# Filler matmuls of constants, wider matmuls and a new order of work in a six-layer decoder kernel

### What is the reference?

```python
x = _layernorm(x + attn(x, ...))                      # causal self-attention
x = _layernorm(x + xattn(x, ctx, ctx, mask, ...))     # cross-attention
x = _layernorm(x + ffn(x, k0, k1, k2, ...))           # +-1 weights, 512>1024>1024>256
# performer: 16 heads of 16, 64 features each
q_prime = relu(einsum('bhtd,hdm->bhtm', q, proj))
k_prime = relu(einsum('bhtd,hdm->bhtm', k, proj))
kv_cumsum = cumsum(einsum('bhtm,bhtd->bhtmd', k_prime, v), axis=2)
context = einsum('bhtm,bhtmd->bhtd', q_prime, kv_cumsum)
norm = einsum('bhtm,bhtm->bht', q_prime, cumsum(k_prime, axis=2))
x = _layernorm(x + (context / (norm + 1e-6)) @ Wout.T + bout)
# mLSTM: 8 heads of 32, q = x, k = v = ctx
D = exp(Dtilde - max_d)                                # decay from the gates, causal
Ctilde = einsum('bhid,bhjd->bhij', q, k) * D / TAU
Htilde = einsum('bhij,bhjd->bhid', Ctilde, v) / (maximum(abs(sum(Ctilde)), exp(-max_d)) + 1e-6)
x = _layernorm(x + groupnorm(Htilde))
# quantised feed-forward with a convolution of 3 taps along the tokens
h = silu(conv(bit_linear(x, w1)))
x = _layernorm(x + bit_linear(h, w2))                  # activations rounded to 8 bits per token
```

### Which lines change?

A new function, `keep_clock`, issues n matmuls of two constants (identb, bar_upper; 128x512 bf16) into a bank that is free and that the next real matmuls overwrite with start=True. It is called in the performer (5 matmuls in the first group of heads, 11 in the second), ahead of the mLSTM's column matmuls (6, in the last batch 12), and in the last batch also ahead of the mLSTM's transposes (8, behind the output projection's read), of the quantised layer's transposes (8), of the transposes of the row maxima (8), and in the down projection of its first tile (4, and 2 before each of its 8 steps). The performer's state matmuls take 68 columns in place of 34, and those of the mLSTM's output 66 in place of 33 (only the last head or pair keeps the old width): the extra columns are overwritten by the next head's matmul, or lie where nothing is read. The tables of times are replaced, so that the order of issue changes on all engines.

```diff
+        def keep_clock(u, n):
+
+            pe.wait_ge(*u.free)
+            for _ in range(n):
+                nc.tensor.matmul(u.bank[:, :], identb[:, :], bar_upper[:, :, :].rearrange("p a b -> p (a b)"), start=True, stop=True)
...
                 for kind, made, src in (("fq", "q", p_qT), ("fk", "k", p_kT)):
                     yield f"perf.{kind}.{c}"
                     four = [fb["perf", b, c, kind, j] for j in range(PAIRS)]
+                    if c > 0:
+                        keep_clock(four[0], 3)
...
                 yield f"perf.ft.{c}"
                 four = [fb["perf", b, c, "ft", j] for j in range(PAIRS)]
+                keep_clock(four[0], 2)
...
                 yield f"perf.state.{c}"
                 u = fb["perf", b, c, "state"]
-                pe.wait_ge(*u.free)
+                keep_clock(u, 3)
...
+                values_ = p_v1[:, :, :, :].rearrange("p t a b -> p t (a b)")
                 for t in range(1, NT):
                     for j in range(PAIRS):
                         h, o = c * HALF + 2 * j, (t - 1) * WIDTH + j * 2 * PV1
-                        ins = nc.tensor.matmul(u.bank[:, o:o + 2 * PV1], kfs[:, t - 1, j * P:(j + 1) * P],
-                                               p_v1[:, t - 1, h:h + 2, :].rearrange("p a b -> p (a b)"), start=True, stop=True)
+                        more = 4 if h + 4 <= PH else 2
+                        ins = nc.tensor.matmul(u.bank[:, o:o + more * PV1], kfs[:, t - 1, j * P:(j + 1) * P],
+                                               values_[:, t - 1, h * PV1:(h + more) * PV1], start=True, stop=True)
...
                 yield f"mlstm.xT{p}"
+                if p == 0 and b == B - 1:
+                    pe.wait_ge(*fb["perf", b, "out", 1].read)
+                    keep_clock(bb["mlstm", b, "xT", 0], 8)
...
             u = bb["mlstm", b, "cols"]
-            pe.wait_ge(*u.free)
+            pe.wait_ge(*gates_final.at(b))
+            keep_clock(u, 12 if b == B - 1 else 6)
             pe.wait_ge(*diagonals.at(b))
...
+                values_ = l_v1[:, t, :, :].rearrange("p a b -> p (a b)")
                 for h in range(LH):
-                    ins = nc.tensor.matmul(u.bank[:, h * LV1:(h + 1) * LV1], cT[:, h, t * P:(t + 1) * P], l_v1[:, t, h, :],
-                                           start=True, stop=True)
+                    more = 2 if h < LH - 1 else 1
+                    ins = nc.tensor.matmul(u.bank[:, h * LV1:(h + more) * LV1], cT[:, h, t * P:(t + 1) * P],
+                                           values_[:, h * LV1:(h + more) * LV1], start=True, stop=True)
...
                 yield f"quant.turn{p}"
                 u = bb["quant", b, "turn", p]
+                if p == 0 and b == B - 1:
+                    pe.wait_ge(*back.normed_v.at(b, back.plain[1, 0]))
+                    keep_clock(u, 8)
...
             u = bb["quant", b, "topT"]
+            if b == B - 1:
+                pe.wait_ge(*convolved.at(b, NF - 2))
+                keep_clock(u, 8)
...
                 u = bb["quant", b, "down", t]
                 pe.wait_ge(*u.free)
+                if t == 0 and b == B - 1:
+                    pe.wait_ge(*magic_added.at(b, 1))
+                    keep_clock(u, 4)
                 for k in range(NF):
+                    if t == 0 and b == B - 1:
+                        keep_clock(bb["quant", b, "down", 1], 2)
                     pe.wait_ge(*q2_made.at(b, k))
```

Of the tables, a few of the changed rows (name, then the times for TensorE, VectorE, ScalarE and GpSimd):

```diff
-    ("cross.q1", 465, None, 318, 251),
+    ("cross.q1", 450, None, 318, 76),
-    ("sign.b0", 635, 842, 727, None),
+    ("sign.b0", 615, 751, 757, None),
-    ("perf.score1.0", 1206, 1278, 1274, None),
+    ("perf.score1.0", 1401, 1278, 1279, None),
-    ("perf.den0.0", 1206, None, None, None),
+    ("perf.den0.0", 1401, None, None, None),
-    ("perf.num0.1", 1597, None, None, None),
+    ("perf.num0.1", 1534, None, None, None),
-    ("perf.out0", 1677, 2094, None, None),
+    ("perf.out0", 1562, 1734, None, None),
-    ("mlstm.xT0", 56, None, 75, -359),
+    ("mlstm.xT0", -29, None, 115, -554),
-PERIOD, LATER = 4004, 160
+PERIOD, LATER = 3914, 160
```

More of the change, by code:

```diff
@@ new lines @@
+    ("self.score2", -21, 142, 148, None),
+    ("self.cv0", -21, 142, None, None),
+    ("self.product0", -21, 142, 148, None),
+    ("self.score3", -21, 142, 148, None),
+    ("self.cv1", -21, 142, None, None),
+    ("self.product1", -21, 142, 148, None),
+    ("self.score4", -21, 242, 187, None),
+    ("self.product2", -21, 242, 187, None),
+    ("self.score5", -21, 242, 232, None),
+    ("self.product3", -21, 242, 232, None),
+    ("cross.q1", 450, None, 318, 76),
+    ("self.rstd0", None, None, None, 76),
@@ new lines @@
+    ("self.rstd1", None, None, None, 76),
+    ("cross.in_rstd0", None, None, None, 76),
+    ("cross.rstd0", None, None, None, 76),
+    ("cross.in_rstd1", None, None, None, 76),
+    ("cross.xT0", 114, None, 276, None),
+    ("self.stats0", None, 142, None, None),
+    ("cross.q0", 227, None, 276, None),
+    ("self.norm0", None, 242, 232, None),
+    ("self.stats1", None, 242, None, None),
+    ("self.norm1", None, 263, 276, None),
+    ("cross.bar0", None, 263, None, None),
+    ("cross.bar1", None, 275, None, None),
@@ new lines @@
+    ("cross.bar2", None, 275, None, None),
+    ("cross.bar3", None, 278, None, None),
+    ("cross.xT1", 308, 342, None, None),
+    ("cross.score0", 450, 342, 318, None),
+    ("cross.score1", 450, 356, 364, None),
+    ("cross.score2", 450, 380, 452, None),
+    ("cross.product0", 450, 380, 452, None),
+    ("cross.score3", 450, 411, 452, None),
+    ("cross.product1", 450, 411, 452, None),
+    ("cross.in_stats0", None, 411, None, None),
+    ("cross.score4", 450, 491, 452, None),
+    ("cross.product2", 450, 491, 452, None),
@@ new lines @@
+    ("cross.score5", 450, 491, 452, None),
+    ("cross.product3", 450, 491, 452, None),
+    ("cross.in_norm0", None, 491, None, None),
+    ("cross.add0", None, 491, None, None),
+    ("cross.stats0", None, 491, None, None),
+    ("cross.in_stats1", None, 491, None, None),
+    ("cross.in_norm1", None, 491, None, None),
+    ("cross.norm0", None, 491, 494, None),
+    ("cross.add1", None, 491, None, None),
+    ("cross.stats1", None, 499, None, None),
+    ("sign.xT0", 506, 534, 527, None),
+    ("cross.norm1", None, 538, 530, None),
@@ new lines @@
+    ("sign.early", 542, None, None, None),
+    ("sign.xT1", 555, 553, 628, None),
+    ("sign.a0", 580, 579, 628, None),
+    ("sign.a1", 580, 601, 628, None),
+    ("sign.a2", 615, 601, 628, None),
+    ("sign.a3", 615, 601, 628, None),
+    ("sign.a4", 615, 601, 628, None),
+    ("sign.a5", 615, 601, 628, None),
+    ("sign.a6", 615, 643, 628, None),
+    ("sign.a7", 615, 643, 628, None),
+    ("sign.b0", 615, 751, 757, None),
+    ("sign.b1", 615, 751, 757, None),
+    ("sign.b2", 908, 751, 757, None),
@@ new lines @@
+    ("sign.b3", 908, 751, 757, None),
+    ("sign.b4", 908, 904, 757, None),
+    ("sign.b5", 908, 948, 1019, None),
+    ("sign.b6", 908, 967, 1019, None),
+    ("sign.b7", 908, 967, 1019, None),
+    ("sign.c0", 908, 978, None, None),
+    ("sign.c1", 908, 978, None, None),
+    ("sign.c2", 908, 978, None, None),
+    ("sign.c3", 908, 983, None, None),
+    ("perf.xT0", 908, None, 1019, 2208),
+    ("perf.v0", 908, 1016, None, None),
+    ("perf.xT1", 908, 1052, None, None),
+    ("sign.stats0", None, 978, None, None),
@@ new lines @@
+    ("sign.norm0", None, 983, 1019, None),
+    ("sign.stats1", None, 1002, None, None),
+    ("sign.norm1", None, 1016, 1108, None),
+    ("perf.qk.0", 1062, 1115, 1108, None),
+    ("perf.v1", 1073, 1115, None, 2208),
+    ("cross.rstd1", None, None, None, 1100),
+    ("perf.fq.0", 1105, 1115, 1119, None),
+    ("perf.q.1", 1116, None, 1119, None),
+    ("perf.fk.0", 1159, 1154, 1137, None),
+    ("perf.ft.0", 1163, 1169, 1158, None),
+    ("perf.k.1", 1159, 1169, None, None),
+    ("perf.state.0", 1169, 1213, None, None),
@@ new lines @@
+    ("perf.score0.0", 1211, 1262, 1263, None),
+    ("perf.score1.0", 1401, 1278, 1279, None),
+    ("perf.score2.0", 1401, 1300, 1305, None),
+    ("perf.score3.0", 1401, 1335, 1331, None),
+    ("sign.rstd0", None, None, None, 1339),
+    ("perf.inverse.0", None, 1345, None, None),
+    ("perf.spread.0", 1401, 1360, 1410, None),
+    ("perf.fq.1", 1401, 1375, 1410, None),
+    ("perf.before.0", 1401, None, None, None),
+    ("perf.den0.0", 1401, None, None, None),
+    ("perf.num0.0", 1401, None, None, None),
@@ new lines @@
+    ("perf.den1.0", 1401, None, None, None),
+    ("perf.num1.0", 1401, None, None, None),
+    ("perf.fk.1", 1401, 1409, 1424, None),
+    ("perf.ft.1", 1430, 1435, 1424, None),
+    ("perf.state.1", 1451, 1474, None, None),
+    ("perf.score0.1", 1451, 1483, 1474, None),
+    ("perf.before.1", 1462, None, None, None),
+    ("perf.score1.1", 1462, 1519, 1520, None),
+    ("perf.den0.1", 1462, None, None, None),
+    ("perf.num0.1", 1534, None, None, None),
+    ("perf.score2.1", 1534, 1546, 1566, None),
@@ L165 @@
```

(192 more changed lines are left out.)

219 lines of the change are left out of this document (7 added, 212 removed).

### Where does the old version spend its time?

The page is one execution under the profiler, slowest core; times in us unless marked ns, Lnnn a source line. Parts: engine busy times, 40 slices in busy tenths (PEclk is TensorE's granted clock), DMA queues, the critical chain, the costliest instruction groups (busy, mean ns, idle before and its releaser), DMA issues.

```text
span 976.8 us, 14543 instructions
## 1 busy us (share of the span) xinstructions
PE 794.0 (81%) x5776; PEld 548.4 (56%) x5816; DVE 606.9 (62%) x1485; ACT 368.6 (38%) x654; POOL 147.5 (15%) x236
## 2 busy tenths in 40 slices
PE   8779976799899787899899878899899878659024
PEld 5554544666665466666755466666755456448012
DVE  1554732247876686557666686557667686547685
ACT  3552122136421364246322364247322454242072
POOL 3110100011412100112312100102312100103200
PEclk9989988899999975999799985999799985957565
DMA  9310000020100000110100000100100000000000
GB/s 361 123 44 1 1 22 1 1 86 2 39 6 1 20 4 2 54 55 2 44 1 1 22 2 1 66 1 1 44 1 1 1 2 1 22 1 1 0 1 22
DMA packets 13508, 25.85 MB, mean 26 GB/s; under 512 B 769, under 2 KB 7041, under 8 KB 13185
## 3 DMA queue, kind: packets, MB, share of 16 engines
q1 hardware_dynamic: 13440, 24.92, 7.2%
HBM read 22.82 MB, written 2.10 MB: 26 GB/s over the span
## 4 chain that ended last, share of the span: by engine, by line
PE 63%; DVE 22%; ACT 7%; issue 5%; another core or an unknown queue 1%; POOL 1%; DVEq 0%; ACTq 0%
PE bank L966 11%; PE bank L812 7%; PE bank L820 6%; PE bank L1037 4%; PE bank L1055 4%; PE bank L860 3%; PE bank L1234 3%; PE bank L954 3%; PE bank L976 2%; PE bank L843 2%; DVE work L1684 2%; PE bank L1007 2%; PE bank L1287 1%; DVE work L1601 1%
## 5 line engine op out<-in xcount | busy, mean ns | idle before, releaser
L2173 POOL TENSOR_TENSOR rstd<-rstd,minus_half 128x2 f32<-128x2 f32 x56 | 43.5, 776 | 494.1 <-DVE rstd L1332 494.1
L966 PE MATMUL bank<-work,f0w 128*128 128x512 f16 x512 | 111.7, 379 | 0.0
L966 PEld LDWEIGHTS bank<-work,f0w 128*128 128x128 f16 x512 | 50.2, 98 | 59.7
L2011 ACT ACTIVATE work<-bank 128x512 f16<-128x512 f32 x64 | 37.8, 595 | 111.7 <-PE bank L966 83.1
L1520 DVE SCALAR_TENSOR_TENSOR work<-bank,work 128x512 f16<-128x512 f32 x64 | 42.3, 687 | 33.4 <-ACT work L2011 33.0
L1404 DVE TENSOR_REDUCE small<-bank 128x1 f32<-128x512 f32 (+3 forms) x32 | 18.6, 582 | 63.7 <-PE bank L844 46.8
L860 PE MATMUL bank<-work 128*128 128x256 f32 x208 | 51.2, 391 | 3.6 <-ACT work L1949 3.6
L1055 PE MATMUL bank<-work 64*128 64x128 f32 x512 | 44.5, 323 | 11.5 <-DVE work L1582 6.4
L2049 ACT ACTIVATE work<-bank 128x512 f32<-128x512 f32 x32 | 19.0, 595 | 86.9 <-PE bank L1055 86.9
L1601 DVE TENSOR_TENSOR work<-bank,upper 128x512 f32<-128x512 f32 x32 | 22.1, 691 | 41.6 <-PE bank L1055 41.6
L1037 PE MATMUL bank<-work 128*128 128x34 f32 x192 | 39.6, 388 | 6.4 <-DVE work L1565 6.4
(11 more groups left out here) (269 smaller groups left out, 1775.4 us busy)
## 6 DMA issues: line engine op xcount, KB each, us to landing
ctxT<-in_ctxT SPq DMA_DIRECT2D x8, 512.0 KB, 4.7
work<-in_mask SPq DMA_DIRECT2D x4, 1024.0 KB, 5.7
xT<-in_xT SPq DMA_DIRECT2D x4, 512.0 KB, 3.5
work<-in_w SPq DMA_DIRECT2D x1, 2048.0 KB, 18.8
ctx<-in_ctx SPq DMA_DIRECT2D x4, 512.0 KB, 3.9
out<-y SPq DMA_DIRECT2D x4, 512.0 KB, 3.1
perf_w<-in_perf_w SPq DMA_DIRECT2D x1, 1536.0 KB, 15.9
x<-in_x SPq DMA_DIRECT2D x2, 512.0 KB, 7.1
```

The source lines that it names most:

```text
L966: ins = nc.tensor.matmul(u.bank[:, :], f0w1[:, k, m * P:(m + 1) * P], h1[part][:, k, :], start=(k == 0 and part == 0), stop=(k == NF - 1 a ...
L2011: nc.scalar.activation(dst[0][:, m, :], u.bank[:, :], ACT.Relu).then_inc(high_made.sem, 1)
L2173: nc.gpsimd.tensor_tensor(s.rstd[:, two], s.rstd[:, two], minus_half[:, 0:2], ALU.pow).then_inc(s.rstd_made.sem, 1)
```

### How fast was the old version?

| | |
|---|---|
| time, median of 3 runs | 980.03 us (978.36 to 984.9) |
| profiled execution, its own time | 978.01 us |
| its span in the trace | 976.8 us |
| PE busy | 794.0 us (81%) |
| PEld busy | 548.4 us (56%) |
| DVE busy | 606.9 us (62%) |
| ACT busy | 368.6 us (38%) |
| POOL busy | 147.5 us (15%) |
| mean granted TensorE clock | 0.867 |
| chain that ended last | PE 63%, DVE 22%, ACT 7%, issue 5%, POOL 1% |

### What was predicted before the run?

TensorE was taken to bound the kernel up to about 845 us, then a last-batch tail chained over VectorE, ScalarE and GpSimd with TensorE's matmuls between. From 980 us, 18 before the tail and 8 in it came off: 954 us, range 934 to 980.

### What happened to the run time?

The kernel now needs 4.4% less time.

| | before | after |
|---|---|---|
| time, median of 4 runs | 982.46 us (978.36 to 987.49) | 938.62 us (935.86 to 945.73) |
| ratio | | 0.9563, 95% interval 0.9487 to 0.9638 |
| profiled execution, its own time | 978.01 us | 945.73 us |
| its span | 976.8 us | 944.5 us |
| mean granted TensorE clock | 0.867 | 0.939 |

The change made the kernel 43.8 us faster by the medians. The profiled execution of after is the slowest of its four runs, so its trace shows 32.3 us of that. Runs that took over 1.5% longer than the fastest of the same kernel, at a lower granted clock, are left out of the ratios, so a ratio is not always that of the two medians. TensorE ran 131 matmuls more in the records and was busy for 20 us less.

The account below looks back on a forecast made before the run.

Parts of the forecast that it names:

- The bound and the mechanism: TensorE bounds the kernel up to about 845 us; the change acts where the granted clock falls to 0.50.
- clock term: Before the tail, about half of 150 us at half clock returns to full, TensorE 85% busy: 27 us removed.
- a net gain of 18 us: Before the tail: 27 us removed by returned clock, 9 us added by early fillers.
- The cost of the fillers: Estimated 0.22 us each at full clock; the 82 early ones cost 18 us of TensorE, +9 after waits.
- one half of 82: Half the early fillers fall into existing waits before the first performer matmuls, the states and the scores, leaving +9 us.
- The wider matmuls cost nothing: Doubling the columns of the states' and outputs' matmuls should cost nothing, as their weight loads fill 5.00 of 5.00 us.
- the width help the clock: Wider matmuls make TensorE do more per load and share with the fillers in the 27 us of returned clock.
- The tail's 8 us: Behind the last performer: column, row and last down projection matmuls can halve, about -6 us; outputs give 2 more.
- these fillers fill idle time: In the tail the fillers wait for the work ahead and mostly fill idle time; no separate size given.
- the fillers ahead of the quantised layer's transposes would end too early: In the tail, the fillers ahead of the turn finish too early to help it; no size given.
- The strongest way to a slower kernel: Clock stays low, 82 fillers take 35 us, waits hide 20, new order adds waits: 995 us; slower had chance 0.09.

### Why was the prediction right, and where its terms missed?

The main cause of the 43.8 us is the fillers' hold on TensorE's clock in the performer. In each of the last three batches that stage took 75 us with 30.7 us of it at half clock, and takes 66.8 us with none; in the first batch 64.1 became 58.1. Together this is 30 us. The two traces lie 32.3 us apart: these 30, and 8 in the stretches behind the first three performers, less 6 by which the traced run of the changed kernel was late already at its first batch's second sign layer, ahead of every filler. With the fillers of the performers and of the first three batches' column matmuls taken out of the changed kernel it ran at 965.26 us, 25 to 27 above the changed kernel's two medians (938.62 and 940.69), and at 0.9902 of the kernel before, where the whole change gave 0.9563 and 0.9621; with the fillers left in place but cut from 512 to 8 columns it ran at 969.62 us, 0.9884. The Trainium skill's page "TensorE: Matmul & The Clock Gate", section "What's actually happening", says that the throttled clock is the default and that activity releases it. The traces agree: over the third batch's performer the mean granted clock was 0.79 before, 1.00 with the fillers and 0.82 with the fillers cut to 8 columns.

**The bound and the mechanism were right.** The prediction put the bound on TensorE before the last batch's tail (the work behind its performer), and the gain on half-clock stretches turned to full clock. PE's busy time in the third batch's performer fell from 61.34 to 52.83 us with the fillers in it (54.17 in a second trace of the changed kernel, which has more of the matmuls on record).

**The size of the clock term was too small.** It took half of some 150 us at half clock to come back, and wrote that half as 65 us, where half is 75. Up to the end of the last performer the trace had 153.6 us at half clock before and 40.9 after, of which 20.5 lie at the start, ahead of any filler. So 113 us came back, three quarters. The guess of one half had no row behind it. Before the tail a net gain of 18 us was forecast, and the performers alone gave 30.

**The cost of the fillers was about right at full clock.** The prediction estimated 0.22 us each. In the changed kernel three fillers behind a wait show as 0.82 us and the features behind them wait only 0.20 us more; the wait that they fill was there before. The Trainium skill's page "TensorE: Matmul & The Clock Gate", section "Back-to-back issue gap", gives N / 2.4 + 2.5 ns at full clock for a single gap from one matmul to the next taken by itself, which makes 215.8 ns for 512 columns. The trace agrees: 512 matmuls of 512 columns at full clock last 111.7 us in the page of the profile, 218 ns each.

How much of that falls into waits was guessed as one half of 82, for waits ahead of the features, the states and the scores. The timeline of the kernel before shows waits of 1.40 and 1.91 us ahead of the features and 1.28 ahead of the scores, but none ahead of that group's 24 state matmuls, and no filler stands ahead of the scores. The runs split the 82 otherwise. The 64 in the performer are paid back many times over. The six ahead of each batch's column matmuls are not: without them, and without those of the performer, the stretches behind the second and the third performer took 83.7 and 83.8 us, with them 85.3 to 85.5. So the twelve in these two stretches cost some 3 us and gave nothing that shows. No run took out the column fillers alone.

**The wider matmuls cost nothing, as predicted**: 24 state matmuls last 2.76 us with 34 columns and 2.76 us with 68. The prediction also let the width help the clock. While the fillers were there little of that was seen: with the narrow ones put back the performers of the last three batches took the same 66.8 us at 1.00, the first batch's 60.9 in place of 58.1, and the whole kernel 944.89 us, at 0.9696 (0.964 to 0.9753) of the kernel before, where the changed kernel has 0.9563 (0.9487 to 0.9638) and 0.9621 (0.9549 to 0.9692). Without full-sized fillers in the performer the width seems to be worth more: with new order, wide matmuls and the last batch's fillers the kernel took 965.26 us, with the new order alone 976.83, and the third batch's performer 72.8 us against 75.7. The last batch's fillers lie behind the last performer, so the difference in the performers is not theirs. The wide matmuls were not run alone.

**The tail's 8 us did not come.** From the last batch's gate matmuls to the end the kernel took 121.6 us before, 121.9 after, and 121.7 with only the last batch's extra fillers taken out. The step that failed is that these fillers fill idle time. The 12 ahead of the column matmuls cannot start before their bank is free, and ScalarE freed it 0.05 us before the last result that the column matmuls themselves need. So they stand on the path with 4.11 us at half clock: the columns began 4.3 us later, and from there to the memory's outputs the faster column and head matmuls gave 2.3 back (13.6 us in place of 15.9). A bank that is free earlier might have let them fill the wait; that was not run. The 8 ahead of the mLSTM's transposes did not reach the gate matmuls, which took 3.66 us before and after. The down projection's fillers do bring its last part to full clock, but they stand on the chain too, and with those of the row maxima they gain 1.2 us at the end (22.4 us against 23.6 without them). The stretch between, 64 us, is mostly a chain of VectorE, ScalarE and GpSimd: it took 64.2 us before at a mean clock of 0.58 and 64.1 after at 0.65. That the fillers ahead of the quantised layer's transposes would end too early was forecast rightly: they ended some 11 us before those transposes, which took 0.6 us with and without them.

**The new order had no term, and was worth about 13 us in the presence of the fillers.** With the old tables under fillers and wider matmuls the kernel took 953.36 us, ratio 0.9759 (0.9698 to 0.9821), against 940.69 us, 0.9621 (0.9549 to 0.9692), with the new ones beside it; the difference of the ratios is 1.4%, and the intervals just don't overlap. The stretches between one performer and the next second sign layer took 90.0, 89.6 and 89.7 us with the old order and 87.0, 85.3 and 85.5 with the new, and the tail from the gate matmuls to the end 124.5 and 122.0. With the new tables alone the kernel was at 1.0036 of before. In that trace the stretches were shorter too (86.6, 85.6 and 85.4 us against 86.5, 91.4 and 91.4), and the performers ahead of them lost part of it (294.2 us in all against 288.9). It was not tried which rows of the tables matter.

**The strongest way to a slower kernel did not happen.** It had the clock stay low under the fillers, at 995 us. The missed terms point in opposite directions: the tail was taken 8 us too good, the clock and the order together some 25 us too poor. So the forecast of 954 us lies 15 above the measured 938.62, and is nearer to it than its terms earned; that part is luck.

### What carries over to other kernels?

Where the rows of a stage with many waits of one or two microseconds show a granted clock of 0.50, matmuls of constants into a bank that is free anyway can pay far more than they cost: here the four performers took 289 us in the kernel before, 288 with new order and wide matmuls but without the early fillers, and 259 with them. They belong in waits that are still going on when the fillers are through; where they can start only when the real matmuls could, they are on the path, and at half clock each costs double (0.43 us in place of 0.22). So look at every wait of a filler, its bank's too: the wait that was written for them here ended 4.8 us before the bank was free. In a stretch whose chain runs over other engines, as this kernel's tail, the clock is worth only the few matmuls in the chain, so count those first.

### What did the runs show of the hardware that was not expected?

A TensorE that the profile shows as busy is not one that keeps its clock. In the kernel before, the engine was busy for 5.00 of 5.00 us, most of them with 34-column matmuls of f32 and weight loads beside them, and had 0.50; and with the fillers cut to 8 columns, PE was busy for 62.03 of 74.30 us of the performer at a mean clock of 0.82, where the full fillers gave 1.00 with 52.83 of 66.80 us busy.

Kernels also differ by where their first half-clock stretches fall. In the first 50 us, ahead of every filler, the mean clock was 0.97 in the trace of before and 0.88 in that of after:

```profile
0.00:50.00 50.00, 41.10 (x145) 26.30 (x146) 18.39 (x65) 23.20 (x39) 13.69 (x26) 0.97 0.61 237
```

```profile
0.00:50.00 50.00, 40.81 (x133) 26.44 (x134) 17.45 (x63) 19.97 (x32) 12.98 (x26) 0.88 0.62 237
```

The first batch's second sign layer began at 80.5 us in the first and at 86.3 in the second. That isn't the new order by itself: with the new tables alone it began at 80.8 us, and with the narrow matmuls put back into the changed kernel at 80.4. So 5 to 6 us of a run can be decided before any filler acts, and one profiled execution of each kernel is not enough for effects of that size.
